# Two sets of 32 queries as one 64-column stationary operand, and four maxima as offsets of the exponentials

**Profiler page.** How to read it: one execution, slowest core, us unless ns; L and a number is a source line. 1 busy time by engine, 2 the same in 40 slices (tenths; PEclk the granted TensorE clock), 3 DMA queues, 4 the chain that set the end, 5 groups by cost and what they waited for, 6 DMA issues and landing times.

```text
span 61.9 us, 2451 instructions; the slowest of 8 cores (60.8 to 61.9 us)
## 1 busy us (share of the span) xinstructions
PE 51.3 (83%) x1018; PEld 37.3 (60%) x1018; DVE 46.9 (76%) x127; ACT 44.7 (72%) x134; POOL 17.4 (28%) x38
## 2 busy tenths in 40 slices
PE   0798869496999799999899899869999999999100
PEld 0233636175877586694579467669797989864000
DVE  1229318659799889979999999957989897886540
ACT  2503998999459999782993991329489799889930
POOL 5700042130292080630000590003921942023000
PEclk9999999999999999999999999999999999999985
DMA  0576979300000000000000000000000000000112
GB/s 0 98 234 109 175 215 369 138 0 0 16 0 0 0 0 16 0 0 11 0 0 0 11 0 11 0 0 11 0 0 11 0 11 0 0 0 0 42 58 69
DMA packets 1722, 2.48 MB, mean 40 GB/s; under 512 B 176, under 2 KB 1200, under 8 KB 1712
## 3 DMA queue, kind: packets, MB, share of 16 engines
q1 hardware_dynamic: 1568, 2.07, 12.6%
q10 hardware_dynamic: 144, 0.26, 1.6%
HBM read 2.07 MB, written 0.26 MB: 38 GB/s over the span
## 4 chain that ended last, share of the span: by engine, by line
PE 48%; ACT 22%; DVE 15%; DMA 6%; issue 4%; ACTq 0%; DVEq 0%
PE ps L1026 8%; PE ps L994 7%; PE ps L1005 7%; DVE nmax L718 6%; ACT mag L346 6%; DMA raw<-angles 6%; PE ps L1047 5%; PE ps L1055 4%; DVE prob_T L732 4%; PE ps L940 4%; PE ps L1061 4%; ACT sq L346 3%; ACT rstd L346 3%; ACT ln_var L346 2%; PE ps L953 2%
## 5 line engine op out<-in xcount | busy, mean ns | idle before, releaser
L346 ACT ACTIVATE prob<-ps 128x480 f32<-128x480 f32 (+1 forms) x20 | 11.0, 552 | 3.0 <-PE ps L1005 2.7
L718 DVE TENSOR_REDUCE nmax<-ps 128x3 fp32r<-128x480 f32 (+2 forms) x24 | 11.6, 547 | 0.6 <-PE ps L994 0.5
L1005 PE MATMUL ps<-nmax,ident_r 128*128 128x480 f32 (+2 forms) x24 | 9.1, 414 | 0.5
L732 DVE STREAM_TRANSPOSE prob_T<-prob 128x960 f32<-128x960 f32 x7 | 8.2, 1175 | 0.7 <-ACT prob L346 0.6
L1026 PE MATMUL ps<-v_heads,prob_T 128*32 128x36 f32 x560 | 7.6, 202 | 0.7 <-issue 0.7
L1026 PEld LDWEIGHTS ps<-v_heads,prob_T 128*32 128x32 f32 x560 | 6.3, 110 | 2.5 <-issue 2.0
L890 PE MATMUL ps<-ident_b 128*128 128x512 bf16 x14 | 5.9, 505 | 1.9 <-POOL ident_b L250 1.9
L346 ACT ACTIVATE ln_var<-mv,const_col 128x1 f32<-128x1 f32 (+1 forms) x17 | 4.9, 290 | 1.9 <-DVE mv L639 1.9
L994 PE MATMUL ps<-rope,q_heads 32*128 32x160 f32 (+4 forms) x128 | 5.6, 304 | 0.4 <-ACT q_heads L346 0.3
L1005 PEld LDWEIGHTS ps<-nmax,ident_r 128*128 128x128 f32 x24 | 4.1, 188 | 2.8 <-DVE nmax L718 2.0
L940 PE MATMUL ps<-n1T,qkv_sb 128*128 128x128 f32 (+1 forms) x24 | 4.6, 327 | 1.2 <-ACT n1T L346 1.2
(11 more groups left out here) (100 smaller groups left out, 110.0 us busy)
## 6 DMA issues: line engine op xcount, KB each, us to landing
late_sb<-late SPq DMA_DIRECT2D x1, 640.0 KB, 7.2
cos_sin<-tables SPq DMA_DIRECT2D x1, 512.0 KB, 6.1
qkv_sb<-qkv SPq DMA_DIRECT2D x1, 358.0 KB, 3.8
raw<-angles ACTq DMA_DIRECT2D x1, 256.0 KB, 3.5
out<-x SPq DMA_DIRECT2D x4, 64.0 KB, 1.6
xt<-x SPq DMA_DIRECT2D x2, 64.0 KB, 3.3
xt<-x SPq DMA_DIRECT2D x1, 128.0 KB, 3.6
```

The lines of the kernel that those rows point to most:

```text
L346: return nc.scalar.activation(*a, **k)
L718: ins = v.tensor_reduce(nmax[:, g, i, m:m + n], src, AX, ALU.max, negate=True)
L732: v.transpose(prob_T[:, i:i + 2, at:at + n], prob[:, i:i + 2, 0:n]).then_inc(turned, 2)
L1005: ins = mm(dst, ident_r[:, :], nmax[:, g, i, m:m + n].unsqueeze(2).to_broadcast([P, n, cs]), start=False, stop=True, skip_group_check=True)
```

**Starting point.**

| what | value |
|---|---|
| time, median of 3 runs | 63.41 us (63.29 to 63.57) |
| the profiled execution | 63.65 us, span 61.9 us on its slowest core (60.8 to 61.9) |
| granted TensorE clock, the eight cores | 0.981 to 1.000 |
| busy: TensorE matmul | 51.3 us (83% of the span), 1018 instructions |
| busy: TensorE weight load | 37.3 us (60%) |
| busy: VectorE | 46.9 us (76%), 127 instructions |
| busy: ScalarE | 44.7 us (72%), 134 instructions |
| busy: GpSimd | 17.4 us (28%) |
| chain that ended last | TensorE 48%, ScalarE 22%, VectorE 15%, DMA 6%, issue 4% |

**Task.**

```python
x = x + 0.5 * spectral(layernorm(x))       # sqrt((x @ cos W)**2 + (x @ sin V)**2)
y = layernorm(x)
# attention of layernorm(y): q, k rotated; 16 heads of 8
mask = (j <= i) & (i - j <= 128)
scores = where(mask, einsum('bqhd,bkhd->bhqk', q, k) * 8 ** -0.5, min)
h = y + (softmax(scores) @ v) @ wo
x = x + h + (silu(n @ w1) * (n @ w3)) @ w2 # n = layernorm(h), HIDDEN = 352
x = x + 0.5 * spectral(layernorm(x))
```

**Modification.**

- The blocks are weighed by group. Two neighbouring blocks (`WEIGHED`) share a stationary operand of 64 columns for every key block that both see, and have one of 32 columns for a key that one of them sees. A tile's quad has 40 instructions before (20 matmuls, two instructions each in the profile); two pairs of blocks now have 24.
- `prob_T` is laid out by key block, so that two neighbouring blocks lie side by side for one key; the transposes write to it through a strided pattern. Groups 3 and 4 are transposed one quad at a time.
- For quads 0 and 1 of groups 3 and 4 (`OFFSET`) there is no shift matmul. The negated maxima go to `nmax_offset`, and the exponential is done block by block, three instructions of 160 columns, with the maxima as its bias.
- `den_ln` and `normalise` of a tile wait for 4, 12, 16 and 20 of the new weighings.
- The order of instructions is changed on TensorE, ScalarE, VectorE and GpSimd from the start of the kernel to the end; on TensorE two warming matmuls between groups 2 and 3 are gone. No other arithmetic is changed.

```diff
-LAST_GROUP = tuple(max(g for g, blocks in enumerate(GROUPS) if blocks[0] < TJ * (t + 1)) for t in range(TILES))
+WEIGHED = (((0, 1), (2, 3)), ((4, 5), (6,)), ((7,), (8, 9)), ((10, 11),), ((12, 13), (14, 15)))
+COMPLETE = (1, 3, 4, 5)
+OFFSET = ((3, 0), (3, 1), (4, 0), (4, 1))
+def handed_back(g, i):
+    return QUADS * g + i + 1 - sum(o <= (g, i) for o in OFFSET)
...
+        nmax_offset = sb("nmax_offset", [P, NG, QUADS, 4])
-        prob_T = sb("prob_T", [P, QUADS, (NJ + 1) * WIN])
+        prob_T = sb("prob_T", [P, QUADS, TJ + NJ, TJ + 1, BQ])
...
+        def turned_blocks(i, blocks, key):
+            return prob_T[:, i, TJ + key, blocks[0] - key:blocks[-1] - key + 1, :].rearrange("p j c -> p (j c)")
+        def turned_to(quads, j, n, seen):
+            first = prob_T[:, quads, TJ + j + 1 - seen, seen - 1, :]
+            head = [first.ap[0]] + ([first.ap[1]] if len(first.ap) > 2 else [])
+            return bass.AP(first.tensor, first.offset, head + [[WIN, n], [WIN - BQ, seen], [1, BQ]])
...
             def exp(g, i):
-                act.wait_ge(shifted, QUADS * g + i + 1)
+                act.wait_ge(shifted, handed_back(g, i))
...
+            def exp_blocks(g, i):
+                act.wait_ge(max_done, QUADS * g + i + 1)
+                act.wait_ge(turned, QUADS * (g - 1) + i + 1)
+                for m in range(len(GROUPS[g])):
+                    part = slice(m * WIN, (m + 1) * WIN)
+                    ins = activation(prob[:, i, part], score_bank(g, i)[:, part], ACT.Exp, bias=nmax_offset[:, g, i, m:m + 1])
+                ins.then_inc(exp_done, 1)
...
-                    ins = v.tensor_reduce(nmax[:, g, i, m:m + n], src, AX, ALU.max, negate=True)
+                    ins = v.tensor_reduce((nmax_offset if (g, i) in OFFSET else nmax)[:, g, i, m:m + n], src, AX, ALU.max, negate=True)
...
-            def weigh(t, i):
-                pe.wait_ge(turned, QUADS * LAST_GROUP[t] + i + 1)
+            def weigh(g, i):
+                pe.wait_ge(turned, QUADS * g + i + 1)
...
-                blocks = range(TJ * t, TJ * (t + 1))
-                for r in range(TJ + 1):
-                    for j in blocks:
-                        key = j - TJ + r
-                        if key >= 0:
-                            part = slice(BQ * (j % TJ), BQ * (j % TJ + 1))
-                            at = FIRST_ENDS[j] - BQ * (j + 1 - key) if j < TJ else j * WIN + r * BQ
-                            ins = mm(CHAIN_BANK[t][part, VC * i:VC * (i + 1)], prob_T[:, i, at:at + BQ], v_heads[:, key, i, :],
-                                     start=(key == max(j - TJ, 0)), stop=(r == TJ), skip_group_check=True)
+                for step in range(TJ + 2):
+                    for pair in WEIGHED[g]:
+                        keys = range(max(pair[-1] - TJ, 0), pair[0] + 1)
+                        keys = [*keys, *(k for k in range(max(pair[0] - TJ, 0), pair[-1] + 1) if k not in keys)]
+                        if step < len(keys):
+                            key = keys[step]
+                            seen = [j for j in pair if j - TJ <= key <= j]
+                            part = slice(BQ * (seen[0] % TJ), BQ * (seen[-1] % TJ + 1))
+                            ins = mm(CHAIN_BANK[pair[0] // TJ][part, VC * i:VC * (i + 1)], turned_blocks(i, seen, key),
+                                     v_heads[:, key, i, :], start=(step == 0), stop=(step == len(keys) - 1), skip_group_check=True)
                 ins.then_inc(weighed, 1)
...
             maximum(3, 3)
+            turn(3, 0)
+            turn(3, 1)
+            turn(3, 2)
+            turn(3, 3)
             normalise(1)
-            turn2(3, 0)
-            turn2(3, 2)
             maximum(4, 0)
-            residual(1)
             maximum(4, 1)
             maximum(4, 2)
+            residual(1)
             maximum(4, 3)
+            normalise(2)
             h_stats_(1)
-            normalise(2)
-            turn2(4, 0)
+            turn(4, 0)
+            turn(4, 1)
             turn(4, 2)
```

More of the change, by code:

```diff
@@ L322, in _ @@
             power(2)
+            ones_columns()
             norm1(2)
@@ L325, in _ @@
             rope_one(0)
-            ones_columns()
             rope_one(1)
             residual_input(0)
+            residual_input(1)
             norm2(0)
-            residual_input(1)
             residual_input(2)
+            residual_input(3)
             norm2(1)
-            residual_input(3)
             residual_sum(0)
@@ L337, in _ @@
             residual_sum(2)
+            gate(1)
             residual_sum(3)
-            gate(1)
             power_2(0)
@@ L427, in den_ln @@
             def den_ln(t):
-                act.wait_ge(weighed, QUADS * (t + 1))
+                act.wait_ge(weighed, QUADS * COMPLETE[t])
                 oT = CHAIN_BANK[t][:, 0:HEADS * (HD + 1)].rearrange("p (h e) -> p h e", h=HEADS)
@@ L490, in _ @@
             turned_x(0)
+            turned_x(1)
             sines()
@@ L495, in _ @@
             x_ln(0)
-            turned_x(1)
             x_exp(0)
@@ L500, in _ @@
             mag_exp(0)
+            x_ln(1)
             turned_x(2)
-            x_ln(1)
             square(1)
+            x_exp(1)
             yn_ln(0)
-            x_exp(1)
             yn_exp(0)
             mag_ln(1)
+            square(2)
             mag_exp(1)
-            square(2)
             normedT(0)
+            y_ln(0)
+            mag_ln(2)
+            yn_ln(1)
+            mag_exp(2)
             x_ln(2)
-            yn_ln(1)
             yn_exp(1)
-            mag_ln(2)
-            mag_exp(2)
             x_exp(2)
-            normedT(1)
             split_heads(0, 0)
@@ L520, in _ @@
             split_heads(0, 2)
+            normedT(1)
+            y_exp(0)
+            y_ln(1)
             yn_ln(2)
             yn_exp(2)
-            y_ln(0)
-            spread_values(0, 0)
+            y_ln(2)
             exp(0, 0)
             exp(0, 1)
+            exp(0, 2)
             normedT(2)
             split_heads(1, 0)
-            exp(0, 2)
             split_heads(1, 1)
@@ L533, in _ @@
             exp(0, 3)
+            spread_values(0, 0)
             spread_values(0, 1)
-            y_exp(0)
             spread_values(0, 2)
@@ L546, in _ @@
             den_ln(0)
+            den_exp(0)
             spread_values(1, 0)
-            den_exp(0)
             attn_T(0)
-            y_ln(1)
+            spread_values(1, 1)
             exp(2, 0)
@@ L554, in _ @@
             exp(2, 2)
-            y_ln(2)
             exp(2, 3)
-            spread_values(1, 1)
+            h_ln(0)
             spread_values(1, 2)
-            h_ln(0)
+            h_exp(0)
             spread_values(1, 3)
+            exp_blocks(3, 0)
+            exp_blocks(3, 1)
             den_ln(1)
+            exp(3, 2)
             den_exp(1)
-            h_exp(0)
-            exp(3, 0)
-            exp(3, 1)
-            y_exp(2)
[L567 to L572, removed]
+            exp(3, 3)
+            normed2T(0)
+            attn_T(1)
+            exp_blocks(4, 0)
+            den_ln(2)
+            y_exp(2)
             den_exp(2)
-            exp(4, 1)
+            exp_blocks(4, 1)
+            exp(4, 2)
             h_ln(1)
             h_exp(1)
-            exp(4, 2)
             attn_T(2)
@@ L595, in _ @@
             sigmoid_ln(2)
-            x2_ln(0)
+            turned_x2(0)
             sigmoid_out(2)
             sigmoid_exp(3)
-            turned_x2(0)
             sigmoid_ln(3)
             sigmoid_out(3)
+            turned_x2(1)
+            x2_ln(0)
             square_2(0)
-            turned_x2(1)
-            x2_exp(0)
             turned_x2(2)
             x2_ln(1)
+            x2_exp(0)
+            x2_exp(1)
             mag2_ln(0)
-            x2_exp(1)
             x2_ln(2)
@@ L722, in turn @@
                 dve.wait_ge(exp_done, QUADS * g + i + 1)
-                n = layout(g)[1][-1]
-                at = GROUPS[g][0] * WIN
-                v.transpose(prob_T[:, i, at:at + n], prob[:, i, 0:n]).then_inc(turned, 1)
+                for m, n, cs, at in even_parts(g):
+                    ins = v.transpose(turned_to(i, GROUPS[g][m], n, cs // BQ), prob[:, i, at:at + n * cs])
+                ins.then_inc(turned, 1)
             def turn2(g, i):
                 dve.wait_ge(exp_done, QUADS * g + i + 2)
-                n = layout(g)[1][-1]
-                at = GROUPS[g][0] * WIN
-                v.transpose(prob_T[:, i:i + 2, at:at + n], prob[:, i:i + 2, 0:n]).then_inc(turned, 2)
+                for m, n, cs, at in even_parts(g):
+                    ins = v.transpose(turned_to(slice(i, i + 2), GROUPS[g][m], n, cs // BQ), prob[:, i:i + 2, at:at + n * cs])
+                ins.then_inc(turned, 2)
             def normalise(t):
-                dve.wait_ge(weighed, QUADS * (t + 1))
+                dve.wait_ge(weighed, QUADS * COMPLETE[t])
                 oT = CHAIN_BANK[t][:, 0:HEADS * (HD + 1)].rearrange("p (h e) -> p h e", h=HEADS)
```

(111 more changed lines are left out.)

**Forecast.** The prediction took the kernel, where the change acts, to be bound first by VectorE, then TensorE. 1.6 us off TensorE less 0.35 on VectorE gave 1.25 us off the path, reordering zero: 62.2 us, range 61.4 to 63.1.

**After the run.** The kernel now needs 42.6% more time.

The kernel takes 90.58 us (90.17 to 90.68, six runs) against 63.30 us (63.05 to 63.57, six runs): a ratio of 1.426 with a 95% interval of 1.419 to 1.434. It is 27 us slower, and the eight cores agree (spans of 84.4 to 88.4 us).

A forecast was written before the change was run, and what follows sets the result against it.

The forecast's parts named there:

- The pace of the weighing: Weighing of a tile and quad, about 0.50 us before: no gain counted; 0.20 us per quad if instructions set the pace.
- The rival: Weighing: 64-column matmuls at twice the price per instruction, longer exponentials and transposes stretching VectorE, 63.9 us; slower given 0.07.
- The sum: Last two groups: 1.6 us off TensorE, 0.35 back on VectorE, so 1.25 us off the path to the last weighing.
- The prices: Groups 3 and 4: a split exponential 0.90 us instead of 0.57; paired transposes of 1175 ns become two of 646 ns.
- ScalarE had the room, and 0.33 us is less than the shift that went: Four split exponentials, last two groups: 1.3 us more on ScalarE fits, each growing less than its 0.40 us shift.

**Why the prediction was wrong.**

The forecast was 62.2 us, faster; the kernel took 90.6 us.

**The pace of the weighing: the step that failed.** The prediction counted nothing for the pace of the weighing, on the ground that a quad's stationary columns stay as many and its instructions fall from 40 to at most 24. (It says 320 columns; by the code they are 640 both times, 20 matmuls of 32 before, 8 of 64 and 4 of 32 now.) Neither columns nor instructions set the pace. The pace was the main cause of the outcome. The new weighing mixes operands of 64 and of 32 columns, and in groups 1 and 2 they alternate. At each change of width TensorE's next matmul started 130 to 156 ns after the one before, where the median is 13 ns within 32 columns and 51 ns within 64, and 84 changes stand in the trace. With the very same weighing instructions sorted, the wide ones first in each quad, the kernel took 73.5 us instead of 90.6: 17 of the 27 us lie in the order of the widths alone. A quad of group 1 fell from 1.74 to 1.03 us by it.

**The clock, which the prediction didn't consider.** From 40.5 to 67.8 us TensorE had half of its clock on the slowest core (0.50, the level of 1.2 GHz), and for 20 to 27 us on each of the others, though it is recorded as busy without a gap on the slowest core (27.0 of 27.0 us). The fall came in the stretch of the alternating weighings of groups 1 and 2. Over their whole runs the cores had a clock of 0.81 to 0.90; with the same instructions sorted, or with every weighing matmul at 32 or at 64 columns, no core had less than 0.95. So the long fall goes with the changes of width; how they bring it about is not shown. The trace has 57 of them more than the sorted kernel's 27; at 0.12 us each ((1.74 - 1.03) / 6) they are 6.8 us, and the other 10 of the 17 us are left to the half clock, an estimate by subtraction. With alternating widths in group 1 alone, one program showed both: two cores kept the clock at 66.6 and 66.9 us, six lost it at 69.2 to 70.5 us. One of the six, at half clock for 10.2 us, needed 3.8 us more for the same work than one that kept it; in proportion the 27.3 us here come to 10 us as well, an estimate too.

**The rival, 64-column matmuls one after the other at twice the price, 0.60 us a quad, 63.9 us in all.** It had the right direction and far too small a size. With every weighing matmul at 64 columns and no change of width a quad took 0.77 us with two pairs in turn (1.53 / 2) and 0.82 us with one pair alone, which is only half of a tile's quad, and the kernel 70.95 us. With every one at 32 columns, and the rest of the change in place, it took 65.15 us, 5.8 us less. So some 25 of the 27 us come from the 64-column operand in all: 17 from the order of widths and the clock that went with it, 8 (73.5 against 65.15) from the 27 changes that the sorted kernel still has, an estimated 3.2 us at 0.12 us each, and from the slower pace of 64 columns even without a change (32 ns an instruction with two pairs in turn, 68 ns with one alone).

**The sum: 1.6 us off TensorE by four shifts, 0.35 back on VectorE, 1.25 us gained.** The prices came out about as estimated: two split exponentials took 1.80 us, 0.90 each, and a single transpose 0.66 us. The path was wrong. With the offsets alone in the kernel before (no shift for the four quads, their exponentials in three pieces), the time rose from 63.39 to 64.57 us. Taking the shifts away opened nothing in group 3: they had run while VectorE took the next maximum and ScalarE was at other work, and the group's first exponential started 1.18 us after the start of its first maximum without the shift, 1.19 us with it. And the step "ScalarE had the room, and 0.33 us is less than the shift that went" failed: ScalarE does the four exponentials of group 3 back to back, and the two longer ones held up the transposes of VectorE by 0.56 us, where it had been full. In group 4 it waited 0.56 us instead of 0.25. ScalarE was busy for only 2.77 of 5.00 us of the stretch, but the room lay behind the four exponentials of group 3, not between them. The two longer waits come to 0.9 of the 1.2 us. On three cores, the longest, TensorE's clock was besides at half from 37 to 40 us; what that adds to the time of the slowest core was not separated.

**What stays open.** The kernel with 32 columns throughout is 1.5 us slower than before. The offsets alone cost 1.2 us in the old order, and the weighing by group takes 8.3 us of the chain instead of 5.2; how the new order of all engines makes up for a part of that was not separated. Nor was the reordering tested alone. Weighing by whole tiles in the new order took 66.8 us, but with gaps of its own.

**What to carry to other kernels.**

Before merging small stationary operands into wider ones, list the widths of TensorE's instructions in their order: every change between 32 and 64 columns cost 0.12 us here, ten times a 32-column instruction at its pace of 12.5 ns, and a stretch full of them went with half the clock, so keep one width in a stretch, or sort by width. Count how many operands stand side by side, not only the instructions: four of 32 columns in turn went at 12.5 ns an instruction, two of 64 at 32 ns, one alone at 68 ns. An engine with a low busy share still has no room inside a burst that paces the full engine behind it.

**What the runs showed of the hardware.**

- A change of operand width between neighbouring matmuls takes 156 ns (64 to 32 columns) and 130 ns (32 to 64) from start to start at the full clock, 232 and 184 ns at the half one, also where the two write different output partitions. Six changes fewer in a quad saved 0.71 us, 0.12 us each.
- The clock fell to half for 20 to 27 us while TensorE was recorded as busy (27.0 of 27.0 us on the slowest core; the ends of matmuls are modelled), in a stretch full of such changes. With the same instructions sorted by width it did not.
- With four shift matmuls left out of the kernel before, three of eight cores had half of the clock from 37 to 40 us, behind a gap of 0.7 to 0.9 us; the other five had such a gap too and kept it.
- An exponential of 128x480 elements took 0.57 us in one piece, and 0.90 to 0.96 us in three of 128x160 with a bias.
